# Mixing layer of a fused decoder: masks on three engines, feed-forward by token tile, up weights as two comparisons, last Hadamard level in the matmul

### Which function is being tuned?

```python
# attention with decay, 32 heads of 8; top-k graph mixing; ternary feed-forward
q, k = tanh(x @ Wq.T), tanh(x @ Wk.T); v = sigmoid(x @ Wv.T)
attn = softmax(q @ k.T / 8 + (i - j) * log(0.45), causal)
out  = attn @ v; out = v_emb1 * out + v_emb0 * (1 - out)
x = layernorm(x + (out @ Wo.T) * sigmoid(x @ Wg.T))
sim = (ctx @ Wq2.T) @ (ctx @ Wk2.T).T / 16              # 256 x 256 of each sequence
A = sigmoid(sim) * (sim >= 76th largest of the row); A = (A + A.T) / 2
x = layernorm(x + (1 - gamma) * x + gamma * A)
def h_bitlinear(x, w):                  # fwht = Walsh-Hadamard along the channels
    return act_quant(fwht(x)) @ weight_quant(w).T   # 8-bit per token; weights -1, 0, 1 times mean|w|
x = layernorm(x + h_bitlinear(silu(h_bitlinear(x, w_gate)) * h_bitlinear(x, w_up), w_down))
```

### What does the change do?

Eight things change, all in the mixing layer but the last.

- Query masks: one of the four copies on ScalarE, one on GpSimd, two on VectorE ahead of the top-k search. Keys are computed in two halves, and the score matmuls of two steps are issued together, four row groups in a row. The value projection comes after the second pair of scores, the gate projection in two parts near the end.
- Mixing tail: the second copy of the attention sums goes to ScalarE, VectorE's work is reordered, the output projection of tile 1 stands ahead of the sum of the weights, and dummy matmuls (`warm_up`) are added.
- The feed-forward's input side goes tile by tile: tile 0 is turned, rotated and rounded before tile 1. The rounding is on ScalarE.
- Gate and down weights become ternary in halves.
- Up weights: GpSimd makes two 0/-1/1 matrices (`w > s/2` and `-(w < -s/2)`), and TensorE adds both products in one accumulation.
- Butterflies have two levels (sums and differences, VectorE and GpSimd), interleaved over tiles and halves.
- The third level goes into the rotation: each output of 256 columns is the sum of two matmuls, with [H, H] and [H, -H].
- The next attention's query projection takes both tiles' own tokens in one matmul of 128 columns in place of two of 64.

```diff
 # TensorE
+        scores(0); by_channel("k", 7, 1, k_ps); scores(1)
+        by_token("v", 6, 0, 0, v_ps); by_token("v", 6, 1, D, v_ps)
+        scores(2)
...
-            for half in range(2):
-                if a:
-                    pe.wait_ge(hg, half + 1)
-                for k, w in enumerate((M.TGT, M.TUT)):
-                    pe.wait_ge(tern_up if k else tern_gate, 1)
+            pe.wait_ge(tern_up, half + 1)
+            for part in (M.TUT, UNDER):
+                for c in range(CH):
+                    last = nc.tensor.matmul(bank(M, 2 + half), Q1T[a][:, c, :], part[:, c, cols],
+                                            start=c == 0 and part is M.TUT, stop=c == CH - 1 and part is UNDER)
...
         def rotate_hidden(a):
-            for half in range(2):
-                pe.wait_ge(hT_sb, 2 * a + half + 1)
-                for j in range(HJ):
-                    last = nc.tensor.matmul(hbank(a, half)[:, j * P:(j + 1) * P], HT[a][:, half * HJ + j, :], M.HAD[:, 0:P],
-                                            start=True, stop=True)
-                last.then_inc(h2, 1)
+            pe.wait_ge(hT_sb, 2 * (a + 1))
+            for j in range(HJ):
+                out = hbank(a, j // 2)[:, (j % 2) * S:(j % 2 + 1) * S]
+                nc.tensor.matmul(out, HT[a][:, j, :], M.HAD[:, 0:2 * P], start=True, stop=False)
+                last = nc.tensor.matmul(out, HT[a][:, HJ + j, :], M.HAD[:, P:3 * P], start=False, stop=True)
+                if j % 2:
+                    last.then_inc(h2, 1)
...
         turn_tokens(0)
+        warm_up(M, 5, 1)
+        rotate(0)
+        warm_up(M, 5, 5)
+        turn_rounded(0)
         turn_tokens(1)
-        rotate(0)
+        warm_up(M, 5, 1)
+        gate_up(0, 0)
         rotate(1)
+        gate_up(0, 1)
         reorder(0)
         reorder(1)
-        turn_rounded(0)
-        gate_up(0)
         turn_rounded(1)
-        gate_up(1)
+        gate_up(1, 0)
+        gate_up(1, 1)
         pe.wait_ge(xr_sb, TPS)
+        warm_up(M, 6, 4)
 # GpSimd
+        def over(half):
+            pool.wait_ge(scale_sb, 1)
+            view = columns(half)
+            nc.gpsimd.tensor_scalar(M.TUT[:, :, half * HF:(half + 1) * HF], view(RAW[1]), HALVES[:, 1:2], None, ALU.is_gt).then_inc(overs, 1)
+        def under(half):
+            view = columns(half)
+            nc.gpsimd.tensor_scalar(view(OVER[1]), view(RAW[1]), HALVES[:, 4:5], -1.0, ALU.is_lt, ALU.mult).then_inc(tern_up, 1)
+        for a in range(TPS):
+            for level in range(2):
+                for half in range(2):
+                    butterflies(pool, nc.gpsimd, ALU.subtract, 1, a, half, level, subbed)
 # VectorE
-            if k == 1:
-                for i in range(2, I0):
-                    nc.vector.tensor_scalar(QM[:, i, :, :]...)       # now ahead of the search
...
-        ternary(0, M.TGT, tern_gate)
-        quantise(0)
-        quantise(1)
-        ternary(1, M.TUT, tern_up)
-        for a in range(TPS):
-            hidden(a, 0)
-            hidden(a, 1)
-            butterflies(dve, nc.vector, ALU.add, 0, a, 2, added)
-        ternary(2, M.TDT, tern_d)
+        quantise(0)
+        norm_apply(M, dve, Y[:, 1:2, :], M.X[:, 1:2, :], [1], rooted, 4).then_inc(x_done, 1)
+        ternary_gate(0); ternary_gate(1)
+        hidden_scale(0)
+        hidden(0, 0)
+        quantise(1)
+        hidden(0, 1)
+        hidden_scale(1)
+        sums(0, 0); hidden(1, 0); sums(0, 1); hidden(1, 1)
+        sums(1, 0); ternary_down(0); sums(1, 1); ternary_down(1)
         quantise_hidden(0)
         quantise_hidden(1)
 # next attention, queries
-            own = XT[:, :, :].rearrange("p c (t h q) -> p c t h q", t=TPS, q=HALF)
+            own = XT[:, :, :].rearrange("p c (b q) -> p c b q", q=HALF)[:, :, 0:4:3, :]
             for g in (2 * pair, 2 * pair + 1):
-                for i in range(TPS):
-                    for c in range(CH):
-                        last = nc.tensor.matmul(bank(M, 1)[:, g * P + i * HALF:g * P + (i + 1) * HALF],
-                                                M.WQ[:, c, g * P:(g + 1) * P], own[:, c, i, i, :], start=c == 0, stop=c == CH - 1)
+                for c in range(CH):
+                    last = nc.tensor.matmul(bank(M, 1)[:, g * P:(g + 1) * P], M.WQ[:, c, g * P:(g + 1) * P], own[:, c, :, :],
+                                            start=c == 0, stop=c == CH - 1)
```

More of the change, by code:

```diff
@@ L336, in layer0 @@
     SUMS = sb("SUMS", [P, 3])
-    HALVES = sb("HALVES", [P, 3])
+    HALVES = sb("HALVES", [P, 6])
     FXT = [M.spare.cut([P, CH, P]) for _ in range(TPS)]
@@ L396, in tensor, with by_channel, by_token @@
             nc.tensor.matmul(bank(M, 0), M.WARM[:, 0:P], M.WARM[:, :], start=True, stop=True)
-        for w, at, loaded, done in (("q", 6, ld_x, q_ps), ("k", 7, ld_k, k_ps)):
-            pe.wait_ge(loaded, 16)
-            for o in range(CH):
-                for c in range(CH):
-                    last = nc.tensor.matmul(bank(M, at)[:, o * S:(o + 1) * S], W[w][:, c, o * P:(o + 1) * P],
-                                            XT[:, c, :], start=c == 0, stop=c == CH - 1)
-            last.then_inc(done, 1)
[L405 to L410, removed]
+        def by_channel(w, at, o, done):
+            for c in range(CH):
+                last = nc.tensor.matmul(bank(M, at)[:, o * S:(o + 1) * S], W[w][:, c, o * P:(o + 1) * P],
+                                        XT[:, c, :], start=c == 0, stop=c == CH - 1)
+            last.then_inc(done, 1)
+        def by_token(w, at, i, first, done):
+            for c in range(CH):
+                last = nc.tensor.matmul(bank(M, at)[:, first:first + D], XT[:, c, i * P:(i + 1) * P],
+                                        W[w][:, c, :], start=c == 0, stop=c == CH - 1)
+            last.then_inc(done, 1)
+        pe.wait_ge(ld_x, 16)
+        by_channel("q", 6, 0, q_ps)
+        by_channel("q", 6, 1, q_ps)
+        pe.wait_ge(ld_g, 16)
+        for k in range(2):
+            last = nc.tensor.matmul(bank(M, 4)[0:DC, k * S:(k + 1) * S], CW[:, S + k * DC:S + (k + 1) * DC],
+                                    CW[:, 0:S], start=True, stop=True)
+        last.then_inc(qg_ps, 1)
+        pe.wait_ge(ld_k, 16)
+        by_channel("k", 7, 0, k_ps)
         pe.wait_ge(qg_sb, 1)
@@ L415, in tensor, with scores @@
         last.then_inc(sim_ps, 1)
-        def by_token(w, at, done):
-            for i in range(TPS):
[L420 to L433, removed]
+        def scores(pair):
+            if pair:
+                pe.wait_ge(exped, 2 * pair - 1)
+            for g in range(G0):
+                s = 2 * pair + g // 2
+                (kt, qt), o, h = STEPS[s]
                 rows = slice(32 * g, 32 * g + 32)
@@ L545, in turn_rounded, with gate_up @@
             last.then_inc(r1T, 1)
-        def gate_up(a):
+        def gate_up(a, half):
             pe.wait_ge(q1T, a + 1)
-            for half in range(2):
-                if a:
-                    pe.wait_ge(hg, half + 1)
-                for k, w in enumerate((M.TGT, M.TUT)):
-                    pe.wait_ge(tern_up if k else tern_gate, 1)
[L554 to L557, removed]
+            if a:
+                pe.wait_ge(hg, half + 1)
+            cols = slice(half * HF, (half + 1) * HF)
+            pe.wait_ge(tern_gate, half + 1)
+            for c in range(CH):
+                last = nc.tensor.matmul(bank(M, half), Q1T[a][:, c, :], M.TGT[:, c, cols], start=c == 0, stop=c == CH - 1)
+            last.then_inc(gu, 1)
+            pe.wait_ge(tern_up, half + 1)
+            for part in (M.TUT, UNDER):
+                for c in range(CH):
+                    last = nc.tensor.matmul(bank(M, 2 + half), Q1T[a][:, c, :], part[:, c, cols],
+                                            start=c == 0 and part is M.TUT, stop=c == CH - 1 and part is UNDER)
+            last.then_inc(gu, 1)
         def turn_hidden(a):
-            pe.wait_ge(added, 5 * (a + 1))
-            pe.wait_ge(subbed, 5 * (a + 1))
+            pe.wait_ge(added, 4 * (a + 1))
+            pe.wait_ge(subbed, 4 * (a + 1))
             if a:
@@ L616, in scalar, with keys, values @@
         act.preload_act_table(ACT.Exp)
-        act.wait_ge(q_ps, 1)
+        act.wait_ge(q_ps, 2)
         nc.scalar.activation(QT[:, :, :].rearrange("p o t -> p (o t)"), bank(M, 6), ACT.Tanh).then_inc(q_sb, 1)
[L619 to L628, removed]
-        act.wait_ge(ld_k, 16)
-        nc.scalar.activation(GAM[:, 0:1], M.EARLY[:, E_GAM:E_GAM + 1], ACT.Tanh, scale=0.5).then_inc(gam_t, 1)
+        act.wait_ge(ld_k, 16)
+        act.wait_ge(q_sb, 1)
+        nc.scalar.activation(QM[:, 1, :, :].rearrange("p o t -> p (o t)"), QT[:, :, :].rearrange("p o t -> p (o t)"), ACT.Copy,
+                             scale=M.EARLY[:, E_PICK + 1:E_PICK + 2]).then_inc(picked_act, 1)
+        def keys(o):
+            act.wait_ge(k_ps, o + 1)
+            nc.scalar.activation(KT[:, o, :], bank(M, 7)[:, o * S:(o + 1) * S], ACT.Tanh).then_inc(k_sb, 1)
+        def values():
```

(157 more changed lines are left out.)

171 lines of the change are left out of this document (80 added, 91 removed).

### What does the profiler show before the change?

The page is one execution under the profiler, slowest core; times in us unless marked ns, Lnnn a source line. Parts: engine busy times, 40 slices in busy tenths (PEclk is TensorE's granted clock), DMA queues, the critical chain, the costliest instruction groups (busy, mean ns, idle before and its releaser), DMA issues.

```text
span 171.6 us, 2588 instructions; the slowest of 8 cores (158.0 to 171.6 us)
## 1 busy us (share of the span) xinstructions
PE 136.9 (80%) x995; PEld 86.2 (50%) x1002; DVE 92.0 (54%) x240; ACT 66.6 (39%) x109; POOL 51.9 (30%) x96
## 2 busy tenths in 40 slices
PE   7997998983629272948594999998996989999980
PEld 2573554552528120947464796675454544454560
DVE  0049973419557976689853004712389660455322
ACT  2114939795850441203414412061026667112300
POOL 5083948902168048760015000000282000020001
PEclk9998888887555888566856578888888888888887
DMA  4999999910000000000000000000000000000000
GB/s 142 233 313 325 316 307 364 334 63 0 0 4 0 4 0 0 0 0 0 0 0 4 0 0 2 0 4 0 4 0 0 0 4 0 0 4 0 0 0 31
DMA packets 2972, 10.54 MB, mean 61 GB/s; under 512 B 592, under 2 KB 1168, under 8 KB 2320
## 3 DMA queue, kind: packets, MB, share of 16 engines
q1 hardware_dynamic: 2816, 9.85, 18.0%
q10 hardware_dynamic: 144, 0.52, 1.0%
HBM read 10.24 MB, written 0.13 MB: 60 GB/s over the span
## 4 chain that ended last, share of the span: by engine, by line
PE 57%; DVE 21%; ACT 6%; issue 6%; POOL 5%; DMA 3%; POOLq 0%; DVEq 0%; ACTq 0%
PE PS L1557 5%; PE PS L435 4%; POOL STEPS L747 3%; PE PS L1396 3%; PE PS L189 3%; PE PS L448 3%; DMA FRONT<-in_xq 3%; PE PS L1061 3%; PE PS L1387 3%; PE PS L1572 2%; PE PS L1377 2%; PE PS L402 2%; PE PS L468 2%; DVE TDT L977 2%; PE PS L591 2%
## 5 line engine op out<-in xcount | busy, mean ns | idle before, releaser
L638 ACT ACTIVATE STEPS<-PS,FRONT 128x1024 f32<-128x1024 f32 x12 | 12.8, 1120 | 5.9 <-PE PS L435 5.9
L747 POOL TENSOR_TENSOR STEPS<-STEPS 128x256 f32<-128x256 f32 (+1 forms) x10 | 11.3, 1128 | 9.2 <-DVE STEPS L943 8.4
L174 POOL TENSOR_SCALAR e_RS<-e_AG 128x1 f32<-128x1 f32 x2 | 0.6, 304 | 37.4 <-DVE e_AG L163 37.4
L435 PE MATMUL PS<-QM,QK 32*128 32x512 f32 x48 | 10.3, 746 | 1.1 <-DVE QM L871 0.9
L1476 DVE TENSOR_REDUCE x_NM<-PS 128x4 f32<-128x1024 f32 x8 | 9.6, 1221 | 2.6 <-PE PS L1377 2.6
L189 PE MATMUL PS<-WARM 128*128 128x512 bf16 x36 | 10.8, 436 | 0.1
L786 POOL TENSOR_SCALAR_AFFINE_SELECT STEPS<-STEPS 128x1024 f32<-128x1024 f32 x8 | 8.6, 1093 | 3.9 <-ACT STEPS L638 3.9
L1450 ACT ACTIVATE STEPS<-PS 128x512 f32<-128x512 f32 x16 | 8.6, 596 | 2.7 <-PE PS L1387 1.5
L174 POOL TENSOR_SCALAR c_RS<-c_AG 128x1 f32<-128x1 f32 x1 | 0.2, 222 | 29.8 <-DVE c_AG L163 29.8
L1557 PE MATMUL PS<-GU,STEPS 128*128 128x512 f32 x16 | 9.0, 705 | 0.0
L567 PE MATMUL PS<-FRONT,STEPS 128*128 128x128 f32 x16 | 3.8, 417 | 5.2 <-POOL STEPS L747 2.9
(11 more groups left out here) (259 smaller groups left out, 315.8 us busy)
## 6 DMA issues: line engine op xcount, KB each, us to landing
GU<-in_GU SPq DMA_DIRECT2D x1, 2048.0 KB, 15.9
RAW<-in_gate SPq DMA_DIRECT2D x1, 1024.0 KB, 11.1
RAW<-in_up SPq DMA_DIRECT2D x1, 1024.0 KB, 13.8
RAW<-in_down SPq DMA_DIRECT2D x1, 1024.0 KB, 16.0
DN<-in_DN SPq DMA_DIRECT2D x1, 1024.0 KB, 17.7
CST<-in_const SPq DMA_DIRECT2D x1, 549.0 KB, 16.7
FRONT<-in_xq ACTq DMA_DIRECT2D x1, 512.0 KB, 4.7
FRONT<-in_Wvg SPq DMA_DIRECT2D x1, 512.0 KB, 8.5
```

The source lines that it names most:

```text
L435: nc.tensor.matmul(bank(M, 2 * (s % 3) + g % 2), KT[rows, o, kt * P:(kt + 1) * P], QM[rows, :, o, qt * P:(qt + 1) * P], start=True, stop=T ...
L638: nc.scalar.activation(PR[:, s, :, :, :].rearrange("p g i q -> p (g i q)"), bank(M, 2 * (s % 3), 2), ACT.Exp, bias=bias, scale=0.125).then ...
L747: nc_eng.tensor_tensor(halves(dst, first, size, h)[which], lo, hi, op).then_inc(done, 1)
```

### What were the times without the change?

| | us |
|---|---|
| median of 3 runs | 175.57 (174.07 to 175.67) |
| the profiled execution, its own time | 173.28 |
| span of its slowest core (core 0) | 171.6, granted TensorE clock 0.768 |
| spans of the other cores | 158.0 to 171.5, clock 0.762 to 0.928 |
| busy in the span of core 0 | TensorE 136.9, VectorE 92.0, ScalarE 66.6, GpSimd 51.9 |

### What was expected?

The kernel was taken as one chain handed between engines, ScalarE pacing attention and VectorE holding the feed-forward. Gains of 3.5 + 2 + 7 + 0.5 = 13 us take 175.57 to about 162.5 us, range 156 to 169 (8 in 10).

### Did it help?

New time over old: 0.900, so faster.

| | before | after |
|---|---|---|
| median of ten runs | 175.35 us (173.37 to 175.72) | 157.57 us (156.98 to 170.45) |
| ratio | | 0.900, 95% interval 0.8942 to 0.9057 |
| profiled execution, its own time | 173.28 us | 157.05 us |
| span of its slowest core | 171.6 us | 155.3 us (core 6) |
| spans and clocks of all cores | 158.0 to 171.6, 0.762 to 0.928 | 150.7 to 155.3, 0.926 to 0.972 |

The kernel is 17.8 us faster, inside the stated range. Times in this document are medians of all executions, while ratios compare the executions near each kernel's fastest. The clock column is a part of the news: four cores of the kernel before stood at a mean granted clock near 0.77, no core of the profiled execution after does. (One execution after took 170.45 us, with cores 0 to 3 at 0.783 to 0.788.)

What follows compares the result with a forecast made beforehand.

Steps and rivals of the forecast that it cites:

- Front, 3.5 us: Attention's front: first scores about 4.2 us earlier, at about 10.6 us, of which 3.5 us is kept at the last weighing.
- Mixing tail, 2 us: Between attention and feed-forward: token tile 0 goes ahead while tile 1 is finished, saving about 2 us.
- feed-forward, 7 us: Feed-forward, where VectorE holds the chain until 77.79 us: about 9 us gained, net of the stretch about 7 us.
- the 5.5 forecast: The front's 3.5 us and the mixing tail's 2 us of forecast gain, taken together.
- The 2.36 us up ternary leaves it: Feed-forward: the making of the ternary up weights, 2.36 us, leaves VectorE's chain, as part of the about 9 us.
- the sentence on the other side: Strongest counter-case: GpSimd's comparisons and differences slow VectorE and arrive late, doubled rotation runs at lower clock; 178 us, slower 0.06.
- the waits on GpSimd between butterflies: Feed-forward: VectorE's 4.3 us of waiting for GpSimd between butterflies is mostly filled by the other tile's work.
- the doubled rotation: Hidden rotation with twice the columns: 3.4 us per tile, about 3.4 us added for two tiles, part of it hidden.
- Queries, 0.5 us: Next layer's query matmuls, merged: a gain of about 0.5 us.
- The start from 175.57 us: The time of the kernel before from which the forecast subtracted its 13 us of gains.

Runs made afterwards that it cites:

- the first comparison: The changed kernel against the kernel before, as first measured: 157.57 us beside 175.35 us, ratio 0.900.
- front and tail alone: New front and mixing tail with the old feed-forward and old query matmuls, against the kernel before: 161.15 us beside 166.15, ratio 0.969.
- feed-forward and queries alone: Old front and mixing tail with the new feed-forward and new query matmuls, against the kernel before: 162.86 us, 3.3 less, ratio 0.974.
- second profile: Profile from the unaltered changed kernel measured once more against the kernel before on one chip: 157.26 us beside 166.05, ratio 0.961.

### Why was the prediction right in its number and not in all its steps?

The main cause of the measured 17.8 us is two things of about equal size. One is the schedule: with neither kernel held below full clock at its start, the change took the median from 166.05 to 157.26 us, 8.8 us (6.4 by the ratio of the executions near the fastest). The other is TensorE's clock: in the first comparison four cores of the kernel before were held at 0.81 of full speed from 11 to 12.5 us on, which made it 175.35 us where it otherwise takes 166.05, 9.3 us; the changed kernel was not held in the profiled execution. The forecast was 13 us, all of it schedule: 4 too many for that, and nothing for the clock. The two errors partly cancelled.

The stages, on cores at which the clock was not held at 0.81; each figure is a mean over those cores of one execution, in us:

| | before | front and tail alone | feed-forward and queries alone | all | all, up weights by Sign and minimum |
|---|---|---|---|---|---|
| last weighing ends | 35.5 | 32.5 | 36.4 | 32.4 | 32.4 |
| from there to the last down matmul | 50.0 | 50.5 | 49.7 | 47.5 | 42.6 |
| from there to the end | 75.7 | 74.4 | 72.7 | 73.5 | 73.0 |

(Before: four cores; the others: eight. The cores of one kernel differ by 1.0 to 3.8 us in a row. In its second profile the changed kernel had 32.7, 48.3 and 73.5.)

**Front, 3.5 us.** Right. Masks out from behind the top-k round and half of the keys first were to let the scores start 4.2 us earlier, and 3.5 of it to be left at the last weighing. On the slowest cores the scores started 3.3 us earlier (11.49 in place of 14.76) and the last weighing ended 4.9 us earlier (32.93 in place of 37.86), but TensorE ran at 1.00 there in place of 0.81. Without that difference the weighing ended 3.1 us earlier.

**Mixing tail, 2 us, and feed-forward, 7 us.** Here the forecast fails. Of the 9 us the two were to give, 2.5 came (50.0 to 47.5 us; 1.7 by the second profile). Each half of the change alone gave next to nothing of it, with 50.5 and 49.7 us: the 5.0 us that front and tail brought together (166.15 to 161.15) look like the 5.5 forecast, but the tail has no part in them. (Tile 0 going ahead while tile 1 is finished needs both halves of the change.) "The 2.36 us up ternary leaves it" counted the VectorE operation that goes and not the four on GpSimd that replace it, which stood only in the sentence on the other side. They took 3.05, 3.87, 2.84 and 3.70 us and were the chain from 40.81 to 55.28 us. With Sign and minimum for the up weights put back and all else changed, the kernel took 152.0 us, 5.3 us less than with the comparisons, and the stage took 42.6 us, 7.4 less than before; that is the missing term. The rest held in the main: the waits on GpSimd between butterflies were nearly gone (VectorE idle 0.1 us before its eight sums, 4.3 us before), and the doubled rotation took 3.7 us per tile where 3.4 were counted; but it was in the chain for both tiles, and was to be partly hidden. The dummy matmuls had no part in the gain: without the 21 of them the changed kernel took 157.50 us, though the clock from 37 to 56 us fell from 0.87 to 0.69.

**Queries, 0.5 us.** Too small. The merged matmuls took twice 0.89 us in place of twice 1.73 at full clock, 1.7 us less, and all that lies behind the last down matmul became 2.2 us shorter (75.7 to 73.5).

**The start from 175.57 us.** The forecast took the level of the kernel before as its schedule's. The profile before had the sign in it: cores of one program, with the same work, from 158.0 to 171.6 us, the four at 0.762 to 0.780 from 169.1 us up and the four at 0.890 to 0.928 up to 162.8. Behind the mixing layer, where only the query matmuls differ, the slowest core took 82.9 us before and 74.0 after, at clocks 0.78 and 0.94; the cores of the kernel before that were not held took 75.7 on average.

**What brings the 0.81.** Shown: more projection matmuls at the start of the program bring it. Four times the query projection in the kernel before gave 180.68 us with four cores at 0.81 from 10 to 11 us on, where the added 6 us alone would have given 172; twice gave 177.02 us with four to eight cores held. The changed kernel with it twice gave 171.12 us and with it four times 175.83 us, held as well. The Trainium skill, "TensorE: Matmul & The Clock Gate" (Seeing it yourself, on the peak-current limiter), tells of a limiter that lowers the clock of a whole die to 13/16 once three of its cores run dense matmuls. By its ratio and its onset under the projections the trace agrees; by its reach it doesn't always, since two cores of each die were held where the kernel before took 175.35 us.

**What stays open.** Why the kernel before was held in the first comparison, by its times in all ten runs (none below 173.37 us; the clocks are known for the profiled one), and in none of 31 on three chips since (none above 166.75). Which chip the first comparison ran on is not known, so something in that chip is a rival that no run tests. Nor is it known what in the change kept the ceiling out on that occasion, where one of its executions had cores 0 to 3 near 0.785 and took 170.45 us. On a chip on which the kernel before was held in none of 13 executions, one of four was held with the feed-forward and queries alone (173.36 us) and one of four with the up weights by Sign and minimum (166.09 us), so a held execution does come without added matmuls. The changed kernel's front has fewer full-height projections before the first scores (half of the keys, no values), which fits, but no run isolates it: with 2 us of matmuls added both kernels were held, so the margin is thinner than these runs can tell.

### What carries over to other kernels?

Work that leaves a busy engine is paid on the one that takes it: price it there, in the chain, before the saved row is counted. Here 2.5 us of VectorE (with the Signs on ScalarE) became 13.5 us of GpSimd, and giving it back is the next 5 us. And before a time is taken as the level to subtract from, look at the clocks and spans of all cores: where equal work takes 158 us on one core and 172 on another, part of a later "gain" may be the clock, and only the same two kernels on another occasion, or at a deliberately equal clock, tell the parts.

### What did the runs show of the hardware?

- A third level of TensorE's granted clock, 0.81, that came between 9.5 and 12.5 us after the program's start and stayed as a ceiling to nearly the end. It took cores in pairs (0, 1, 6, 7; or 2 to 5; or 2 to 7; or all eight; in some executions one whole die, as 0 to 3 at 170.45 us) and cost these kernels 9 to 13 us beside the work added. Matmuls worth 2 us at the start brought it in all ten timed executions that had them.
- GpSimd needs 2.84 to 3.05 us for a 128x1024 comparison of f32 into bf16 and 3.70 to 3.87 us with a multiplication behind it; VectorE's compare-and-minimum of the same size takes 1.2 us for the gate and up weights, 1.66 us for the gate weights while GpSimd compares, and 1.75 us for the down weights with or without those comparisons.
- In the query matmuls, each pass with its own weight load, an f32 pass of 64 columns took as long as one of 128: sixteen of 64 took 1.73 us and eight of 128 took 0.89 us, which is 0.11 us each, at full clock in both.
- Dummy matmuls that raise the clock from 0.69 to 0.87 in a stretch whose chain is on other engines change nothing in the time.
